# Second attention: q, k and v as three products of rounded parts, v for one token half of two pairs at a time

### Which function is being tuned?

```python
x = x + _layernorm(_L0_attn_ref(_layernorm(x), w_qkv, w_out))          # first attention, 16 heads of 8
x = x + _layernorm(_L0_ffn_ref(_layernorm(x), ...))

# _L0_ffn_ref: B, S, D = 16, 256, 128; H, DH = 16, 64; 8 experts of 512
h = layernorm(x, ln_g, ln_b)
q = (h @ Wq).reshape(B, S, H, DH).transpose(0, 2, 1, 3)
k = (h @ Wk).reshape(B, S, H, DH).transpose(0, 2, 1, 3)
v = (h @ Wv).reshape(B, S, H, DH).transpose(0, 2, 1, 3)
q = l2norm(q) * q_scale
k = l2norm(k) * k_scale
logits = where(causal, einsum('bhid,bhjd->bhij', q, k) * 10.0, -1e9)
out = einsum('bhij,bhjd->bhid', softmax(logits), v)
out = out.transpose(0, 2, 1, 3).reshape(B, S, H * DH) @ Wo
h = layernorm(out, ln_g, ln_b)
gate = softmax(h @ gate_w + gate_b)
moe = sum over the experts e of gate_e * (gelu(h @ w1_e + b1_e) @ w2_e + b2_e)
return layernorm(moe, ln_g, ln_b)
```

### Which lines change?

The three weight matrices and the turned input are each split into a rounded part (`_hi`, type fp32r) and the remainder (`_lo`, also fp32r). q, k and v are then hi·hi + hi·lo + lo·hi, accumulated in PSUM. GpSimd splits the weights in its program of the last batch of the first attention; `_lo` is written over the raw weights, `_hi` over the buffer `stk` of the first attention. For each batch ScalarE writes `hT` and `hT_hi`, and GpSimd subtracts them into `hT_lo`. v is made for one half of the tokens and two pairs at a time (256 columns) where it was made for all tokens and one pair (two products of 128 columns). The copy of the expert stage's input on GpSimd moves one turn later.

```diff
+        wqkv_hi = over("wqkv_hi", work_at, [P, 3, H2 * D2], F32R)
+        wqkv_lo = over("wqkv_lo", wqkvo_at, [P, 3, H2 * D2], F32R)
+        hT_hi, hT_lo = (over(f"hT_{n}", work_at + (3 * H2 * D2 + i * S) * 4, [P, S], F32R) for i, n in enumerate(("hi", "lo")))
...
+            def b_weight_parts():
+                pool.wait_ge(s_wb, 16 * 5)
+                pool.wait_ge(a_st, turn_of[NB - 3, "c", NP - 1] + 1)
+                for i in range(3):
+                    raw = wqkvo[:, i * H2 * D2:(i + 1) * H2 * D2]
+                    nc.gpsimd.tensor_tensor(wqkv_hi[:, i, :], raw, one[:, :].broadcast_to([P, H2 * D2]), ALU.mult).then_inc(b_w_hi, 1)
+                    pool.wait_ge(b_w_hi, i + 1)
+                    nc.gpsimd.tensor_tensor(wqkv_lo[:, i, :], raw, wqkv_hi[:, i, :].bitcast(F32), ALU.subtract).then_inc(b_w_lo, 1)
...
             for b in range(-1, NB):
+                if b == NB - 1:
+                    b_weight_parts()
...
+                    if more and p == NP - 3 and t == 1:
+                        b_low_hT(b + 1)
...
-                    if keep and p == 5 and t == 0:
+                    if keep and p == 6 and t == 0:
                         b_keep_input(b - 1)
+
+            def b_low_hT(b):
+                pool.wait_ge(b_hT_hi, b + 1)
+                nc.gpsimd.tensor_tensor(hT_lo[:, :], hT[:, :], hT_hi[:, :].bitcast(F32), ALU.subtract).then_inc(b_hT_lo, 1)
...
             def b_project_qk(b, p):
                 if p == 0:
-                    pe.wait_ge(b_hT, b + 1)
+                    pe.wait_ge(b_hT_lo, b + 1)
...
-                nc.tensor.matmul(QK2[p % 2][:, 0:S], wq_sb[:, w], hT[:, :], start=True, stop=True)
-                nc.tensor.matmul(QK2[p % 2][:, S:2 * S], wk_sb[:, w], hT[:, :], start=True, stop=True).then_inc(b_qk_ps, 1)
+                for a in range(2):
+                    dst = QK2[p % 2][:, a * S:(a + 1) * S]
+                    nc.tensor.matmul(dst, wqkv_hi[:, a, w], hT_hi[:, :], start=True, stop=False)
+                    nc.tensor.matmul(dst, wqkv_hi[:, a, w], hT_lo[:, :], start=False, stop=False)
+                    last = nc.tensor.matmul(dst, wqkv_lo[:, a, w], hT_hi[:, :], start=False, stop=True)
+                last.then_inc(b_qk_ps, 1)
...
-                for i in range(ST):
-                    last = nc.tensor.matmul(OV2[:, S + i * P:S + (i + 1) * P], hT[:, i * P:(i + 1) * P],
-                                            wv_sb[:, p * P:(p + 1) * P], start=True, stop=True)
-                last.then_inc(b_v_ps, 1)
+                i, pairs = p % ST, slice(p // ST * S, (p // ST + 1) * S)
+                dst, tokens = OV2[:, S:2 * S], slice(i * P, (i + 1) * P)
+                if p == 0:
+                    pe.wait_ge(b_hT_lo, b + 1)
+                nc.tensor.matmul(dst, hT_hi[:, tokens], wqkv_hi[:, 2, pairs], start=True, stop=False)
+                nc.tensor.matmul(dst, hT_lo[:, tokens], wqkv_hi[:, 2, pairs], start=False, stop=False)
+                nc.tensor.matmul(dst, hT_hi[:, tokens], wqkv_lo[:, 2, pairs], start=False, stop=True).then_inc(b_v_ps, 1)
...
             def b_norms(b, p, start, after_x):
                 if after_x:
-                    pe.wait_ge(b_hT, b + 2)
+                    pe.wait_ge(b_hT_hi, b + 2)
...
             pe.wait_ge(a_exp, NB * NP)
+            pe.wait_ge(b_w_lo, 3)
...
                 nc.scalar.activation(hT[:, :], N2[:, 0:S], ACT.Identity, bias=vcols[:, R_B:R_B + 1],
-                                     scale=vcols[:, R_G:R_G + 1]).then_inc(b_hT, 1)
+                                     scale=vcols[:, R_G:R_G + 1])
+                nc.scalar.activation(hT_hi[:, :], N2[:, 0:S], ACT.Identity, bias=vcols[:, R_B:R_B + 1],
+                                     scale=vcols[:, R_G:R_G + 1]).then_inc(b_hT_hi, 1)
...
-                nc.scalar.copy(vpair[:, p % 8, :, :], OV2[:, S:2 * S].rearrange("p (j d) -> p j d", j=ST)).then_inc(b_v, 1)
+                q = p // ST * ST
+                nc.scalar.copy(vpair[:, q:q + ST, p % ST, :], OV2[:, S:2 * S].rearrange("p (q d) -> p q d", q=ST)).then_inc(b_v, 1)
```

More of the change, by code:

```diff
@@ L211, in sandwich_kernel @@
         a_mv, a_lnv, a_rstd = ({i: sem(f"a_{n}{i}") for i in (0, 2)} for n in ("mv", "lnv", "rstd"))
-        b_xh, b_hT_ps, b_hT, b_qk_ps, b_sq, b_n_ps, b_ln, b_rr, b_k, b_v_ps, b_v = (
-            sem("b_" + n) for n in ("xh", "hT_ps", "hT", "qk_ps", "sq", "n_ps", "ln", "rr", "k", "v_ps", "v"))
+        b_xh, b_hT_ps, b_qk_ps, b_sq, b_n_ps, b_ln, b_rr, b_k, b_v_ps, b_v = (
+            sem("b_" + n) for n in ("xh", "hT_ps", "qk_ps", "sq", "n_ps", "ln", "rr", "k", "v_ps", "v"))
         b_s, b_m, b_exp, b_rec, b_pn, b_t, b_pT, b_pv, b_oT, b_y, b_link = (
             sem("b_" + n) for n in ("s", "m", "exp", "rec", "pn", "t", "pT", "pv", "oT", "y", "link"))
+        b_w_hi, b_w_lo, b_hT_hi, b_hT_lo = (sem("b_" + n) for n in ("w_hi", "w_lo", "hT_hi", "hT_lo"))
         b_mv, b_lnv, b_rstd = ([sem(f"b_{n}{i}") for i in range(3)] for n in ("mv", "lnv", "rstd"))
@@ L382, in expert_weights, with b_normalize @@
                 nc.gpsimd.tensor_tensor(lo, raw, hi, ALU.subtract).then_inc(w_lo, 1)
-            def b_normalize(b, p, keep):
+            def b_normalize(b, p, keep, more):
                 for t in range(2):
+                    if more and p == NP - 3 and t == 1:
+                        b_low_hT(b + 1)
                     h = 2 * p + t
@@ L426, in c_result @@
                     "p (i d) -> p i d", i=CT), ALU.add).then_inc(c_fin, 1)
+            b_low_hT(0)
             for b in range(NB):
                 for p in range(NP):
-                    b_normalize(b, p, b > 0)
+                    b_normalize(b, p, b > 0, b < NB - 1)
                     if p in (2, 4):
```

### What did one profiled run look like?

One profiled execution on the slowest core, in us unless ns is written; L12 is line 12 of the kernel. 1 busy time (PEld: TensorE's weight loads), 2 busy tenths in 40 slices (PEclk: granted clock), 3 DMA queues, 4 the chain that ended last, 5 costly groups with the idle time before them and its releaser, 6 DMA issues.

```text
span 1502.9 us, 28566 instructions
## 1 busy us (share of the span) xinstructions
PE 1410.2 (94%) x9030; PEld 973.0 (65%) x9030; DVE 1029.8 (69%) x3977; ACT 1094.9 (73%) x2706; POOL 426.9 (28%) x525
## 2 busy tenths in 40 slices
PE   4989998999799999999999999999979999999994
PEld 3655555655466666666666666666668777877783
DVE  4655656565277777677777776767636888888886
ACT  2566756666488888888888888988757777877772
POOL 1111111110043333333333333333412332333323
PEclk9976858675699999999999999999989999999998
DMA  2000000001100000000000000000032111211200
GB/s 64 3 2 3 3 2 3 3 2 33 41 9 9 7 7 0 7 7 7 7 7 7 0 7 7 7 7 0 1 52 64 44 55 50 56 48 47 55 29 14
DMA packets 26625, 29.18 MB, mean 19 GB/s; under 512 B 2044, under 2 KB 16950, under 8 KB 26550
## 3 DMA queue, kind: packets, MB, share of 16 engines
q1 hardware_dynamic: 26550, 28.22, 6.8%
HBM read 25.46 MB, written 2.23 MB: 18 GB/s over the span
## 4 chain that ended last, share of the span: by engine, by line
PE 85%; DVE 6%; ACT 5%; issue 2%; POOL 1%; DMA 0%; POOLq 0%; SPq 0%; DVEq 0%; ACTq 0%
PE twin L831 10%; PE twin L842 9%; PE bank L706 8%; PE bank L736 7%; PE twin L726 7%; PE bank L587 6%; PE bank L696 5%; PE twin L749 4%; PE twin L687 4%; PE twin L717 4%; PE twin L688 4%; PE twin L550 4%; PE twin L715 4%; PE twin L536 3%; PE bank L516 2%
## 5 line engine op out<-in xcount | busy, mean ns | idle before, releaser
L389 POOL TENSOR_TENSOR shared<-shared,rblk 128x384 f32<-128x384 f32 x256 | 211.8, 827 | 439.9 <-DVE rblk L1282 439.9
L1149 DVE TENSOR_REDUCE nm<-twin 128x4 f32<-128x1024 f32 x128 | 156.7, 1224 | 130.9 <-PE twin L536 128.8
L1083 ACT ACTIVATE twin<-twin,vcols 128x512 f32<-128x512 f32 x256 | 171.5, 670 | 85.0 <-PE twin L831 82.6
L1371 DVE TENSOR_TENSOR hid_lo<-twin,hid_hi 128x512 fp32r<-128x512 f32 x256 | 166.3, 686 | 65.8 <-ACT hid_hi L1090 60.0
L1287 DVE COPY shared<-twin 128x384 f32<-128x384 f32 x256 | 142.2, 555 | 34.9 <-PE twin L726 34.9
L411 POOL TENSOR_TENSOR khat<-khat,rr 128x512 f32<-128x512 f32 x56 | 72.7, 1298 | 264.8 <-DVE rr L1388 264.8
L1090 ACT CAST hid_hi<-twin 128x512 fp32r<-128x512 f32 x256 | 147.8, 615 | 0.0
L936 ACT ACTIVATE hTres<-twin 128x1024 f32<-128x1024 f32 x128 | 130.6, 1023 | 16.8 <-PE twin L550 14.8
L706 PE MATMUL bank<-sq,blockones 128*128 128x512 f32 x256 | 135.0, 609 | 2.1 <-ACT sq L999 2.0
L726 PE MATMUL twin<-ident,shared 128*128 128x128 f32 x768 | 133.4, 283 | 3.2 <-POOL shared L389 1.8
L1018 ACT ACTIVATE shared<-shared,nmax 128x256 f32<-128x256 f32 x256 | 127.4, 498 | 0.0
(11 more groups left out here) (162 smaller groups left out, 3195.2 us busy)
## 6 DMA issues: line engine op xcount, KB each, us to landing
work<-gates_t SPq DMA_DIRECT2D x64, 256.0 KB, 3.3
fin<-in_L_ffn_w SPq DMA_DIRECT2D x16, 256.0 KB, 2.7
xres<-in_L_attn_x SPq DMA_DIRECT2D x4, 512.0 KB, 5.9
out<-fin SPq DMA_DIRECT2D x8, 256.0 KB, 2.2
stk<-nmT SPq DMA_DIRECT2D x64, 8.0 KB
wqkvo<-in_L_ffn_Wq SPq DMA_DIRECT2D x1, 512.0 KB, 3.9
wqkvo<-in_L_ffn_Wk SPq DMA_DIRECT2D x1, 512.0 KB, 4.7
wqkvo<-in_L_ffn_Wv SPq DMA_DIRECT2D x1, 512.0 KB, 5.3
```

Of the source, the lines that this page charges most:

```text
L389: nc.gpsimd.tensor_tensor(pr, pr, rblk[:, p % 2, t, :].unsqueeze(2).broadcast_to([P, 3, P]), ALU.mult).then_inc(b_pn, 1)
L1083: nc.scalar.activation(HB[c][:, :], HB[c][:, :], ACT.Gelu_apprx_tanh, bias=vcols[:, b1_at:b1_at + 1], scale=1.0).then_inc(c_gelu, 1)
L1149: nc.vector.tensor_reduce(dst, SR[:, :].rearrange("p (t i s) -> p t i s", t=2, i=ST), X_AXIS, ALU.max, negate=True).then_inc(a_max, 1)
L1371: nc.vector.tensor_tensor(hid_lo[:, s % 2, c, :], HB[c][:, :], hid_hi[:, s % 2, c, :].bitcast(F32), ALU.subtract).then_inc(c_lo, 1)
```

### What were the times without the change?

| | |
|---|---|
| time, median of 3 runs | 1502.16 us (1501.22 to 1506.15) |
| the profiled execution's own time | 1504.67 us |
| its span | 1502.9 us |
| PE / PEld busy | 1410.2 us (94%) / 973.0 us (65%) |
| DVE / ACT busy | 1029.8 us (69%) / 1094.9 us (73%) |
| POOL busy | 426.9 us (28%) |
| chain that ended last | PE 85%, DVE 6%, ACT 5%, issue 2%, POOL 1% |
| 440 to 1060 us | PE busy 620.0, ACT 514.9, DVE 446.2, POOL 226.8 us; granted clock 1.00 |

### Did it help?

The edit saved 1.1% of the run time.

The changed kernel takes 1486.76 us (median of four runs, 1484.34 to 1489.01), beside 1503.62 us for the kernel before. The ratio is 0.9887, with a 95% interval of 0.9862 to 0.9913. It is faster by about 1.1%, or 17 us.

What follows compares the result with a forecast made beforehand. The prediction took TensorE to set the second attention's pace, up to ScalarE's slack of 0.37 us a pair. Saving 28 us less 6 and 1.5 us, about 20 us, gave 1482 us, range 1466 to 1499 us.

Steps and rivals of the forecast that it cites:

- The cause: Second attention, paced by TensorE: nine rounded products take 1.05 to 1.15 us against 1.32 us, saving about 0.22 us a pair.
- ScalarE's wait of 0.37 us before the logarithm: Second attention, each pair: ScalarE idles 0.37 us waiting for TensorE's norms, leaving room for the 0.22 us saved.
- The copy: Second attention: ScalarE writes the turned input twice, giving back 0.4 us for each of fifteen batches, 6 us.
- The start: First batch of the second attention: the extra copy and GpSimd's subtraction precede its first product, about 1.5 us given back.
- The splitting of the weights: Last batch of the first attention: splitting on nearly idle GpSimd, counted as nothing, though with only some microseconds of room.
- The sum: Whole kernel: 28 us saved over 128 pairs, less 6 and 1.5 us, about 20 us gained.
- The other side: Second attention: weight loads not hidden, 0.19 us a product, 0.4 us more a pair, kernel near 1553 us; slower: chance 0.10.

### Why was the prediction right, and where it missed?

The prediction was 1482 us, with 1466 to 1499 us as the range; 1486.76 us was measured.

**The cause.** It said that the second attention runs at TensorE's pace, and that nine rounded products of 256 columns issue in 1.05 to 1.15 us where the float32 products of q, k and v took about 1.32 us. This is the cause of the gain. One float32 product of 256 columns held TensorE for 0.44 us, three rounded ones hold it for 0.35 us, and a plain turn fell from 4.83 to 4.59 us, by 0.24 us; forecast were 0.22 us. So the nine cost about 1.32 - 0.24 = 1.08 us, inside the stated 1.05 to 1.15 us (nine times the 0.13 us given as the upper bound would be 1.17 us). With only q and k in rounded parts a turn fell by 0.15 us, with only v by 0.09 us, and with v regrouped but left in float32 by 0.01 us. So it is the rounding that pays, and the regrouping of v alone does not. The Trainium skill, page "TensorE: Matmul & The Clock Gate", section "Back-to-back issue gap", gives N / 2.4 + 2.5 ns between isolated matmuls of N columns at full clock. By that page an estimate is 109 ns for 256 columns and 216 ns for 512. The trace, back to back and each product with its own weight load, has 117 and 233 ns, 7 to 8% more.

**What it missed.** It held that 0.22 us fit into ScalarE's wait of 0.37 us before the logarithm, and so counted the gain in all 128 turns. That wait is of a plain turn. In two turns of each batch ScalarE also computes a reciprocal root, and there TensorE's norms wait for ScalarE's squares. This is the place in the changed kernel, on ScalarE and TensorE's weight loads:

```profile
785.02 0.19 ACT L1051 ACTIVATION_READ_ACCUMULATOR shared<-shared,nmax 128x1 f32 x1
785.11 0.28 ACT L910 ACTIVATE rstd<-mv,epsln 128x2 f32<-128x2 f32 x1
...
785.42 0.20 ACT L912 ACTIVATE rstd<-rstd 128x2 f32<-128x2 f32 x1
785.53 0.59 ACT L1031 ACTIVATE sq<-twin 128x512 f32<-128x512 f32 x1
...
786.17 0.30 PEld L735 LDWEIGHTS bank<-sq,blockones 128*128 128x128 f32 x2 [0.18 <-ACT sq L1031]
```

q and k were issued by 784.67, but the squares start only at 785.53, behind the root. The chain that sets such a turn in the kernel before is squares, norms, scores, v product, copy of v, exponentials, root, squares. v is in it, q and k are not. ScalarE had little slack there: of 4.88 us it stood idle for 0.15 us before the copy of v, which waited for the product, and for 0.10 us before the logarithm. Here is the place before the copy of v (timelines of ScalarE), first in the kernel before, then in the changed one:

```profile
765.70 0.63 ACT L1010 ACTIVATE rr<-rr 128x512 f32<-128x512 f32 x1
766.48 0.37 ACT L1003 COPY work<-bank 128x256 f32<-128x256 f32 x1
```

```profile
783.26 0.63 ACT L1043 ACTIVATE rr<-rr 128x512 f32<-128x512 f32 x1
783.95 0.37 ACT L1036 COPY work<-bank 128x256 f32<-128x256 f32 x1
```

The wait of 0.15 us is down to 0.06 us, and that is the whole gain of 0.09 us. In the changed kernel the last product of v ends at 783.91 and ScalarE's own work before the copy at 783.89, so the two paths are level, and ScalarE is busy for 4.59 of the 4.80 us: such a turn is now about as long as ScalarE's own work. With q and k alone in rounded parts these turns stayed at 4.88 us; with v alone they fell to 4.79 us, the length that they have in the changed kernel. With four of the nine products left out they still took 4.79 us, so nothing more taken from q and k shortens them, while plain turns fell as far as 4.36 us. The missing 0.15 us in two turns of 16 batches is 4.8 us. This is the largest term that the forecast did not have.

**The copy.** It counted 0.4 us a batch, 6 us, for ScalarE's second writing of the turned input. With that copy given to GpSimd the turn fell from 5.56 to 5.26 us: 0.30 us in each of fourteen batches and 0.46 us in the first, 4.7 us. The direction was right and the size a little high. The turn was 5.56 us long in every kernel with the second copy, with q and k alone rounded, with v alone, with both, and with four products left out: it no longer depends on TensorE's products, and so it gives back the more, the more they are shortened.

**The start.** The extra steps ahead of the first product were put at 1.5 us. From the transposes of the input to the first product of q it was 1.38 us (396.55 to 397.93) and is 2.63 us (399.76 to 402.39), 1.25 us more.

**The splitting of the weights.** It counted nothing for it, since GpSimd is nearly idle in the last batch of the first attention. That step failed: in the profiled execution the splitting delayed the end of the first attention by about 1.7 us. VectorE's two normalizations ran beside it and took 4.42 us in place of 0.60 us, and the next step of the attention, a reciprocal on VectorE, had to wait behind them. The two rows are the reciprocal before the normalizations and the one behind them, first in the kernel before, then in the changed one:

```profile
383.69 0.21 DVE L1163 RECIPROCAL rsum<-bank 128x8 f32<-128x8 f32 x1 [3.43 <-PE bank L594]
...
387.46 0.21 DVE L1163 RECIPROCAL rsum<-bank 128x8 f32<-128x8 f32 x1 [2.50 <-PE bank L594]
```

```profile
385.23 0.21 DVE L1196 RECIPROCAL rsum<-bank 128x8 f32<-128x8 f32 x1 [3.18 <-PE bank L616]
...
390.68 0.19 DVE L1196 RECIPROCAL rsum<-bank 128x8 f32<-128x8 f32 x1
```

The distance is 3.77 us before and 5.45 us after. With v regrouped and nothing split it was 3.81 us, with the v weights alone split 3.96 us, with the q and k weights split 5.05 us, and with all three split 4.72 us where the input was copied once and 5.87 us where four of the nine products were left out; how much is lost depends on where the operations of the two engines meet. From the second reciprocal to the end of the stage all these kernels take the same 9.1 us.

**The sum.** 128 turns at 0.24 us are 30.7 us, less 4.8, 4.7 and 1.25 us, which is 20.0 us. The two traces show 20.0 us for the same stretch (21.2 us from the first product of q to the first of the experts, less 1.25 us). That the forecast had about 20 us too is partly luck: the plain turn gained 2.7 us more over the stage than the 28 us counted, the second copy cost 1.3 us less, and the two turns without the full gain took 4.8 us away. The span fell by 16.8 us only. Of the 3.2 us between, 1.7 us are the splitting. The rest comes from before anything new ran: the changed kernel was 3.4 us behind there and made up 1.9 us of it until the first of the two reciprocals (36.55 us in place of 38.43 us, at a granted clock of 0.63 in place of 0.54). The additions of the first attention's result to the input on GpSimd show both ends, first in the kernel before, then in the changed one:

```profile
345.26 0.72 POOL L356 TENSOR_TENSOR xres<-xres,tmp 128x256 f32<-128x256 f32 x1 [8.03 <-ACT tmp L926]
...
396.53 0.72 POOL L356 TENSOR_TENSOR xres<-xres,tmp 128x256 f32<-128x256 f32 x1 [10.42 <-ACT tmp L926]
```

```profile
348.68 0.73 POOL L360 TENSOR_TENSOR xres<-xres,tmp 128x256 f32<-128x256 f32 x1 [8.02 <-ACT tmp L956]
...
399.74 0.72 POOL L360 TENSOR_TENSOR xres<-xres,tmp 128x256 f32<-128x256 f32 x1 [4.10 <-ACT tmp L956]
```

At 345 us the changed kernel is 3.4 us late and at 397 us it is 3.2 us late. The granted clock from 40 to 340 us was 0.76 before and 0.74 after; in four of the experiments' kernels the first of these additions lay anywhere from 345.3 to 348.4 us. Whether the program has a share in the 3.4 us was not tested, nor was it tested how far the 1.7 us of the splitting differ between executions.

**The other side.** It was that the weight load of a rounded product would not hide behind 256 columns and each would take 0.19 us. The weight loads last 0.19 us each, but they start 0.12 us apart like the products, so they overlap. That way did not come about.

```profile
784.32 0.19 PEld L711 LDWEIGHTS twin<-hT_hi,wqkv_hi 128*128 128x128 f32 x1
784.43 0.19 PEld L712 LDWEIGHTS twin<-hT_lo,wqkv_hi 128*128 128x128 f32 x1
```

### What carries over to other kernels?

Read the cost of a matmul from the distance between starts, not from its duration: here three rounded products of 256 columns take 0.35 us against 0.44 us for one float32 product, a gain of a fifth of the product's time and no more. Before counting a gain in every turn of a loop, look at the slack in each kind of turn: the 0.37 us of a plain turn was not there in the turns with extra work on the next engine, and those went by a chain that did not hold the shortened products. An operand that is needed both exact and rounded is better rounded by an engine with time to spare, here GpSimd (28% busy before), than by one that closes the loop. But an engine with time to spare is not free to use everywhere: before counting nothing for its work, look at what the other engines do in the same microseconds, as VectorE here.

### What did the runs show of the hardware that was not expected?

VectorE was held up by GpSimd while the weights were split. Its two normalizations of the input take 0.60 us together in the kernel before, and took 4.42 us in the changed one, from the first's start to the second's end (timelines of VectorE, and of VectorE and GpSimd):

```profile
384.37 0.60 DVE L1126 TENSOR_SCALAR xh<-tmp,mv,rstd 128x128 f32<-128x128 f32 x2
```

```profile
386.34 4.42 DVE L1159 TENSOR_SCALAR xh<-tmp,mv,rstd 128x128 f32<-128x128 f32 x2
386.35 1.90 POOL L367 TENSOR_TENSOR wqkv_hi<-wqkvo,one 128x1024 fp32r<-128x1024 f32 x1
388.34 2.34 POOL L369 TENSOR_TENSOR wqkv_lo<-wqkvo,wqkv_hi 128x1024 fp32r<-128x1024 f32 x1
```

The pair starts with one of GpSimd's operations and ends at 390.76, just behind the second (390.68). With two weights split, and again with the input copied once, the pair took 2.62 us and ended just behind one such operation; with one weight split it came at their end and took 0.59 us. The Trainium skill, page "SBUF — State Buffer", section "Who interferes with whom", says that VectorE and GpSimd share one pair of ports as an exclusive lock, and that a `tensor_scalar` in its two-port mode waits for the whole of a GpSimd instruction that has the ports first; these lengths agree. The delay reached the values of the first attention, where TensorE waited 2.00 us for VectorE in place of 0.56 us, and it is the 1.7 us told above. The kernel with v regrouped and nothing split does without it (3.81 us between the two reciprocals).

The turns of the loop repeat within 0.02 us in the kernel before and in the changed one, while the time of the whole kernel scattered by several microseconds, from the first attention and the ends of the second, where the granted clock varied between executions (0.65 to 0.99 from 400 to 440 us).
